# A two-layer graph network: GpSimd gathers all eight tiles of a chunk, instead of seven with the eighth picked by TensorE

**Trace summary.** One profiled execution on the slowest core, in us unless ns is written; L12 is line 12 of the kernel. 1 busy time (PEld: TensorE's weight loads), 2 busy tenths in 40 slices (PEclk: granted clock), 3 DMA queues, 4 the chain that ended last, 5 costly groups with the idle time before them and its releaser, 6 DMA issues.

```text
span 598.0 us, 13969 instructions
## 1 busy us (share of the span) xinstructions
PE 513.5 (86%) x4151; PEld 394.0 (66%) x4151; DVE 435.7 (73%) x1621; ACT 371.6 (62%) x662; POOL 377.6 (63%) x382
## 2 busy tenths in 40 slices
PE   4286998999989989879979988998988898699993
PEld 2065886888768768668768766876866676344532
DVE  6995898788748758666766775877576745879875
ACT  7566886788858858767867876775333333550054
POOL 6777777777777777777777777777777770000000
PEclk9997999899979989989999998999686967699998
DMA  7632554554435444343453453452235110000002
GB/s 143 141 76 49 119 116 109 116 116 110 111 81 115 107 103 116 84 118 75 118 118 83 110 118 71 120 121 62 48 70 101 26 25 7 0 1 1 2 1 54
DMA packets 89145, 48.75 MB, mean 82 GB/s; under 512 B 76253, under 2 KB 77668, under 8 KB 89070
## 3 DMA queue, kind: packets, MB, share of 16 engines
q1 hardware_dynamic: 75949, 35.40, 25.1%
q0 software_dynamic: 11968, 12.28, 10.5%
q10 hardware_dynamic: 1152, 0.16, 0.2%
HBM read 46.86 MB, written 0.93 MB: 80 GB/s over the span
## 4 chain that ended last, share of the span: by engine, by line
PE 49%; POOL 22%; issue 9%; DMA 8%; DVE 5%; ACT 2%; POOLq 0%; DVEq 0%; ACTq 0%
POOL rows L523 22%; PE ps L670 11%; PE ps L593 10%; PE ps L630 9%; DMA rows<-in_x,idx 8%; PE ps L849 6%; PE ps L615 4%; PE ps L854 2%; PE ps L609 2%; PE ps L599 1%; PE ps L882 1%; DVE pair L1282 1%; PE ps L620 1%; PE ps L888 1%; PE ps L579 0%
## 5 line engine op out<-in xcount | busy, mean ns | idle before, releaser
L523 POOL DMA_INDIRECT rows<-in_x,idx x374 | 376.3, 1006 | 115.8 <-issue 103.3
L670 PE MATMUL ps<-whot,rows 128*128 128x108 f32 x816 | 180.9, 306 | 37.6 <-DMA rows<-in_x,idx 35.9
L593 PE MATMUL ps<-pair,ohp 128*125 128x500 bf16 x416 | 171.9, 416 | 16.5 <-DVE ohp L1286 10.9
L670 PEld LDWEIGHTS ps<-whot,rows 128*128 128x128 f32 x816 | 141.6, 210 | 55.8 <-issue 39.5
L990 ACT CAST adj<-ps 125x500 f32 x208 | 123.0, 592 | 88.2 <-PE ps L599 72.0
L977 ACT ACTIVATE u<-u,own 128x768 uint8<-128x768 uint8 (+1 forms) x168 | 152.7, 959 | 32.5 <-DMA u<-codes_scratch 30.4
L1282 DVE TENSOR_SCALAR pair<-iota_h,comb 128x500 bf16<-128x500 int16 x416 | 128.4, 371 | 48.5 <-PE ps L599 46.8
L630 PE MATMUL ps<-xs,u 125*128 125x192 bf16 x1050 | 135.4, 254 | 0.9 <-issue 0.9
L630 PEld LDWEIGHTS ps<-xs,u 125*128 125x128 fp8e4 x1050 | 93.4, 104 | 25.3 <-issue 4.4
L1286 DVE TENSOR_SCALAR ohp<-iota_h,srcp 128x125 bf16<-128x125 int16 x416 | 108.5, 272 | 0.6 <-issue 0.6
L1297 DVE TENSOR_TENSOR agg<-agg,ps 128x24 f32 x416 | 74.6, 179 | 21.3 <-PE ps L615 17.2
(11 more groups left out here) (208 smaller groups left out, 372.0 us busy)
## 6 DMA issues: line engine op xcount, KB each, us to landing
u<-codes_scratch SPq DMA_DIRECT2D x42, 400.0 KB, 4.1
rows<-in_edge_attr SPq DMA_DIRECT2D x51, 256.0 KB
rows<-in_x,idx POOLq DMA_INDIRECT x374
x_now<-in_x SPq DMA_DIRECT2D x25, 31.2 KB
adj<-in_x SPq DMA_DIRECT2D x1, 700.0 KB
xs<-in_x SPq DMA_DIRECT2D x1, 700.0 KB
out<-u SPq DMA_DIRECT2D x3, 224.0 KB
adj<-in_edge_attr SPq DMA_DIRECT2D x1, 576.0 KB
```

The source lines that it names most:

```text
L523: pool.indirect_dma_start(rows[:, s, t, 0:C], None, x, bass.IndirectOffsetOnAxis(ap=idx[:, at:at + 1], axis=0)).then_inc(gathered[0][0] if ...
L593: return nc.tensor.matmul(m_ps[0:PN, bank_of(phase, g), 0:PAIRS], ohp[:, par, t, :], pair[:, par, t, :], start=(n == 0), stop=(n == GROUP ...
L670: last = nc.tensor.matmul(z_ps[:, half, at:at + ZW], rows[:, s, t, :], whot[:, par, t, :], start=True, stop=True)
```

**Timings so far.**

| what | value |
|---|---|
| time, median of 3 | 600.25 us (598.08 to 603.91) |
| the profiled execution | 599.81 us, span 598.0 us |
| TensorE busy | 513.5 us (86%) |
| TensorE weight loads | 394.0 us (66%) |
| VectorE busy | 435.7 us (73%) |
| ScalarE busy | 371.6 us (62%) |
| GpSimd busy | 377.6 us (63%) |
| mean granted clock of TensorE | 0.921 of full speed |
| chain that ended last | TensorE 49%, GpSimd 22%, issue 9%, DMA 8%, VectorE 5%, ScalarE 2% |

**Computes.**

```python
# layer 0: spline convolution; W is 8 x 64 x 64
B = zeros((E, 8)).at[arange(E)[:, None], idx].add(weights)      # from edge_attr_3
xj = x[src]                                                      # the gather
msg = (B[:, :, None] * xj[:, None, :]).reshape(E, 512) @ W.reshape(512, 64)
out = segment_sum(msg, dst) / maximum(cnt, 1)[:, None] + x @ root
x = layernorm(x + elu(batchnorm(out)))
# layer 1
agg = segment_sum(x[src] + edge_attr_64, dst)
x = layernorm(x + batchnorm(relu(agg @ W1 + b1) @ W2 + b2))
```

**Change tried.** GpSimd issues eight gathers for every chunk. TensorE's picks, the codes, the one-hots, the three-part copy of x, and the buffers, loads and semaphores for them go. The late buffers that shared memory with the copy of x get memory of their own, and one check of VectorE and ScalarE's wait for it (CHECKED) stand at another pair of chunks.

```diff
-    TAKEN = CH - 1
-    TAKE_FROM, TAKE_TO = SLOTS - 1, NCH - 2 * SLOTS + 1
-    SHARES = {t: range(NT * (t - 1) // 6, NT * t // 6) for t in range(1, 7)}
...
-        xs = sb("xs", [P, NT, PARTS * C], BF16)
-        late = xs[:, :, :].rearrange("p t c -> p (t c)").bitcast(F32)
+        late = sb("late", [P, NT * C + 12 * C])
...
-        CHECK_AT = N - HOTS // 2 - 3 * T
-        CHECKED = CHECK_AT // C
+        CHECK_AT = N - 3 * T
+        CHECKED = 4
...
# SyncE
-            for at in (slice(0, EVEN), slice(EVEN, PN)):
-                sp.dma_start(x_raw[at], node_major(x)[at]).then_inc(x_loaded, 16)
...
-                if taken_too:
-                    sp.wait_ge(taken, c - TAKE_FROM)
-                    sp.sem_inc(begun, 1)
-                    load_codes(c, s % 2)
...
# GpSimd, gather_chunk
-                for t in range(TAKEN if one_taken else CH):
+                for t in range(CH):
...
# TensorE
-            def take_rows(c, par, t):
-                if t == min(SHARES):
-                    pe.wait_ge(hots_ready, c - (TAKE_FROM - 1))
-                    if not isinstance(c, int) or c > TAKE_FROM:
-                        pe.wait_ge(taken_kept, c - TAKE_FROM)
-                    pe.sem_inc(begun, 1)
-                for j in SHARES[t]:
-                    last = nc.tensor.matmul(taken_ps, hots[par][:, j * P:(j + 1) * P], xs[0:PN, j, :],
-                                            start=(j == 0), stop=(j == NT - 1))
-                if t == max(SHARES):
-                    last.then_inc(taken, 1)
...
-                    if takes_next and t in SHARES:
-                        take_rows(i * SLOTS + (s + 1), prev, t)
...
-                        pe.wait_ge(gathered[s][half], second_half(i, c, s) if half else i * GATHERED + GATHERED)
+                        pe.wait_ge(gathered[s][half], i * GATHERED + GATHERED)
                         pe.wait_ge(zsb_ready, c * 2 + (half + 1))
-                    if one_taken and t == TAKEN:
-                        pe.wait_ge(taken_kept, c - (TAKE_FROM - 1))
...
# ScalarE, ahead of the chunks
-            act.wait_ge(src_taken_loaded, 16)
-            act.wait_ge(zero_ready, 4)
-            for j in range(NT):
-                last = nc.scalar.activation(above[:, j * P:(j + 1) * P], src_taken, ACT.Relu,
-                                            bias=tile_starts[0:TAKES, j:j + 1])
-            last.then_inc(prepared, 1)
-            act.wait_ge(prepared, ABOVE)
-            nc.scalar.activation(made, above, ACT.Relu, scale=-1.0, bias=top[0:TAKES, 0:1]).then_inc(prepared, 1)
-            act.wait_ge(prepared, CODES)
-            act.dma_start(codes_dram, made).then_inc(codes_stored, 16)
...
# ScalarE, in the chunks (four pieces each)
-                last = nc.scalar.activation(of, of, ACT.Abs_reciprocal_sqrt, bias=own[:, 0:1], scale=SHARP)
...
# VectorE
-            dve.wait_ge(prepared, CODES)
...
-                dve.wait_ge(taken, c - (TAKE_FROM - 2))
-                nc.vector.tensor_reduce(
-                    bass.AP(rows, offset=slot * (CH * P) + TAKEN * P, ap=[[SLOTS * CH * P, P], [1, C]]),
-                    taken_ps.rearrange("p (n c) -> p c n", n=PARTS), AX.X, ALU.add).then_inc(taken_kept, 1)
```

More of the change, by code:

```diff
@@ L76, in gnn_two_layers @@
     TPP = 2 * TPA
-    TAKEN = CH - 1
-    TAKE_FROM, TAKE_TO = SLOTS - 1, NCH - 2 * SLOTS + 1
-    TAKES = TAKE_TO - TAKE_FROM
     LEAD = 3
[L83 to L86, removed]
-    SHARES = {t: range(NT * (t - 1) // 6, NT * t // 6) for t in range(1, 7)}
-    PIECES = (range(0, 7), range(7, 13), range(13, 19), range(19, NT))
     HIGH_BITS = -0x0F0F0F10
@@ L98, in gnn_two_layers @@
     assert N - (T - FINAL * CH) * (WIN - 1) >= NE and 0 < NT - EARLY <= TPB
-    assert NCH % SLOTS == 0 and TAKE_TO <= NCH - SLOTS and TAKE_TO * CH * P <= E
+    assert NCH % SLOTS == 0
     assert 0 <= LASTROWS < TB and P == 2 * C and HID == P and FULL == T - 1 and GPC % MB == 0
@@ L157, in gnn_two_layers @@
         std = late[0:PN, LATE + 11 * C:LATE + 12 * C]
[L160 to L163, removed]
         u = sb("u", [P, N])
@@ L167, in gnn_two_layers @@
         xt = sb("xt", [C, PN])
[L168 to L173, removed]
-        tile_starts = sb("tile_starts", [P, NT])
-        top = sb("top", [P, 1])
-        own = sb("own", [P, 1])
-        own_i = sb("own_i", [P, 1], I32)
-        CHECK_AT = N - HOTS // 2 - 3 * T
-        CHECKED = CHECK_AT // C
+        tile_starts = sb("tile_starts", [P, NT])
+        CHECK_AT = N - 3 * T
+        CHECKED = 4
         check = u[:, CHECK_AT:CHECK_AT + 3 * T].rearrange("p (n t) -> p n t", n=3)
@@ L230, in gnn_two_layers @@
         x1_dram = nc.dram_tensor("x1_scratch", (N, C), F32).ap()
-        codes_dram = nc.dram_tensor("codes_scratch", (TAKES, HOTS), U8).ap()
         ps = ctx.enter_context(nc.psum_tensor("ps", [P, 8, 512], F32))
         z_ps, t_ps, m_ps = ps[:, 0:2, :], ps[:, 2:4, :], ps[:, 4:4 + MANY, :]
-        taken_ps = ps[:, 7, 0:PARTS * C]
         sum_banks = ps[:, 2:6, :]
@@ L245, in gnn_two_layers @@
         src_loaded, dst_loaded, ea3_loaded = sem("src_loaded"), sem("dst_loaded"), sem("ea3_loaded")
-        x_loaded, weights_loaded = sem("x_loaded"), sem("weights_loaded")
+        weights_loaded = sem("weights_loaded")
         late_loaded = sem("late_loaded")
[L248 to L253, removed]
         pool_step = sem("pool_step")
@@ L422, in load_x, with load_chunk @@
                 sp.dma_start(x_now[:, :], x[bass.ds(n * PN, PN), :]).then_inc(x_copied, 16)
-            def load_codes(c, par):
-                sp.dma_start(codes[par], codes_dram[bass.ds(c - TAKE_FROM, 1), :].to_broadcast([P, HOTS])
-                             ).then_inc(codes_loaded[par], 16)
             for s in range(SLOTS):
                 load_ea(s, s)
-            sp.wait_ge(codes_stored, 16)
-            load_codes(TAKE_FROM, TAKE_FROM % 2)
-            def load_chunk(i, s, taken_too=True):
+            def load_chunk(i, s):
                 c = i * SLOTS + s
@@ L437, in load_chunk @@
                     load_x(i * (SLOTS // STEP) + (s // STEP - 1))
-                if taken_too:
-                    sp.wait_ge(taken, c - TAKE_FROM)
-                    sp.sem_inc(begun, 1)
-                    load_codes(c, s % 2)
             for c in range(SLOTS, NCH - SLOTS):
-                load_chunk(c // SLOTS, c % SLOTS, taken_too=(c < TAKE_TO))
+                load_chunk(c // SLOTS, c % SLOTS)
             def load_counts(e, b):
@@ L456, in _ @@
             for s in range(SLOTS - 1):
-                load_chunk(NCH // SLOTS - 1, s, taken_too=False)
+                load_chunk(NCH // SLOTS - 1, s)
                 if s == 1:
@@ L460, in _ @@
                     load_counts(0, 2)
-            sp.wait_ge(taken, TAKES + 1)
-            sp.wait_ge(taken_kept, TAKES)
             for at in (slice(0, EVEN), slice(EVEN, PN)):
@@ L503, in _ @@
             nc.gpsimd.memset(ident[:, :], 0.0).then_inc(pool_step, 1)
-            nc.gpsimd.iota(own_i[:, :], pattern=[[0, 1]], base=-PN, channel_multiplier=1).then_inc(iota_ready, 1)
             nc.gpsimd.iota(iota_i[:, :], pattern=[[1, PAIRS]], base=0, channel_multiplier=0).then_inc(iota_ready, 1)
@@ L508, in _, with gather_chunk @@
                                     base=0, pattern=[[-1, P]], channel_multiplier=1).then_inc(ident_ready, 1)
-            def gather_chunk(r, n, in_step=True, last=False, one_taken=True):
+            def gather_chunk(r, n, in_step=True, last=False):
                 c, s = r * AHEAD + n, n % SLOTS
@@ L528, in _ @@
             for c in range(SLOTS):
-                gather_chunk(0, c, in_step=False, one_taken=(c >= TAKE_FROM))
+                gather_chunk(0, c, in_step=False)
             for c in range(SLOTS, NCH):
-                gather_chunk(c // AHEAD, c % AHEAD, last=(c == NCH - 1), one_taken=(c < TAKE_TO))
+                gather_chunk(c // AHEAD, c % AHEAD, last=(c == NCH - 1))
             def gather_again(of, layer):
@@ L644, in _, with chunk @@
             count_pairs(0, 0, 1, 0, phase_of(0)).then_inc(m_ready, 1)
-            def chunk(i, s, phase, next_phase, first=False, turns=True, one_taken=True, takes_next=True,
-                      sums_missed=False):
+            def chunk(i, s, phase, next_phase, first=False, turns=True, sums_missed=False):
                 c, par = i * SLOTS + s, s % 2
@@ L763, in last_chunk @@
                     else:
-                        pe.wait_ge(gathered[s][1], second_half(i, c - SLOTS, s) + STEP * 16)
+                        pe.wait_ge(gathered[s][1], i * GATHERED + STEP * 16)
                     products(ts, 1 - n)
@@ L770, in _ @@
             for s in range(SLOTS):
[L771 to L774, removed]
+                chunk(0, s, phase_of(s), phase_of(s + 1), first=(s == 0))
             for c in range(SLOTS, NCH - 1):
-                chunk(c // SLOTS, c % SLOTS, phase_of(c), phase_of(c + 1), turns=(c < NCH - STEP), one_taken=(c < TAKE_TO),
```

(77 more changed lines are left out.)

**Effect.** The kernel now needs 8.8% more time.

| | before | after |
|---|---|---|
| time, median of 10 | 601.43 us (598.08 to 607.25) | 652.85 us (651.18 to 656.61) |
| ratio | | 1.0878, 95% interval 1.0845 to 1.091 |
| span of the profiled execution | 598.0 us | 648.4 us |
| last gather starts | 493.1 us | 544.0 us |
| span left after that start | 104.9 us | 104.4 us |

The kernel became 51.4 us slower. The gathers end 51 us later, and what comes after them takes as long as before.

The account below looks back on a forecast made before the run. The prediction took GpSimd's gathers to bound the kernel: 600.25 us before, plus 53.8 us for 42 added gathers at 1.28 us, less 2 us, gave 652 us, range 642 to 661 us.

Parts of the forecast that it names:

- That GpSimd's gathers set the pace: Where the change acts, GpSimd's gathers bound the time: 374 of them, at least 1.25 us each with gap, mean pitch 1.31 us.
- The price of an added gather: On GpSimd, each of the 42 added gathers was priced at 1.28 us, 53.8 us in all.
- The 2 us taken off: Deduction of 2 us for start-up work that goes and gathers that now wait for TensorE and would not then.
- That the removed work would bring nothing: Removing 135.4 us of TensorE picks and 152.7 us of ScalarE one-hots was given no gain in the forecast sum.
- The stretch without picks as a sample of the kernel after: From 450 to 495 us the old kernel already ran eight gathers a chunk without picks: 34 in 43 us, 1.29 us each.
- That a lower clock may give back a few us, in the tail too: TensorE's clock, low for more of the time, may return a few of the 2 us deducted, also after the last gather.
- The other side that was priced: Rival: TensorE, 86% busy, paces the chunks and holds gathers back; a level 600 us needs 1.18 us a gather; chance 2 in 100.

**Why the prediction was right.**

The main cause is that GpSimd issues 42 more gathers, that each takes its 1.25 us of GpSimd, and that nothing overlaps them, as GpSimd runs one gather after the other from start to end. With the 42 gathers added to the kernel before and all of TensorE's picks left in place, the time was 652.94 us, against 652.85 us for the changed kernel and 601.43 us before. With neither the picks nor their gathers it was 603.61 us.

- **That GpSimd's gathers set the pace** was the first step, read from their idle time: almost all of it "issue", 0.3 us before each, and a mean pitch of 1.31 us from first to last. It held. In the changed kernel no gap between two gathers was longer than 0.31 us. Leaving one or two gathers out of 42 chunks of the changed kernel took the time down to 603.6 and 553.9 us; the kernel before, with one gather fewer in 42 chunks and all picks kept, took 548.0 us.
- **The price of an added gather** was put at 1.28 us, 53.8 us in all, less 2 us for start-up work and held-back gathers. Measured: the last gather moved by 51 us. The sum held within 1 us, its parts less well. The timelines show that a gather costs 0.95 us and a gap of 0.30 us, so 42 add 52.5 us. What gathers take beyond 0.95 us adds up to 21.2 us in the kernel before and 19.6 us in the changed one. Most of it falls on gathers that start while VectorE runs a product of 1.05 us, and there is one such product for each chunk, however many gathers there are. So the price of 1.28 us, which lets part of these longer gathers grow with their number, is 0.03 us too high. The 2 us taken off had nearly the right size (1.6 us) by luck, and the wrong reason: no gather had been held back by TensorE. How many gathers meet that product changes from run to run: with 332 to 416 gathers of whole rows, what they take beyond 0.95 us adds up to 18.7 to 28.2 us, and both ends of this range come from runs with 332.
- **That the removed work would bring nothing** was the step that decides the sign. It held and was even generous: without picks and without their gathers the kernel was 1.0051 times as long as before (1.0008 to 1.0094), not shorter. 135 us of TensorE and 153 us of ScalarE had been off the path that sets the end.
- **The stretch without picks as a sample of the kernel after** (45 us late in the kernel before, clock 0.75, 1.29 us a gather) was the best evidence. (33 gathers start there, 1.30 us apart; the 34th in the count had begun before.) The changed kernel looks like it all through: clock 0.73 to 0.77 from 75 to 450 us and 58 or 59 gathers in each 75 us.
- **That a lower clock may give back a few us, in the tail too**, did not show in the changed kernel: 104.4 us of span follow the start of the last gather, 104.9 before (the prediction had said about 104). The changed kernel's mean clock is 0.79 against 0.921; its float32 products take 370 ns instead of 306, and yet TensorE waits 91.4 us for gathered rows, up from 35.9. The slower matmuls fill time in which it would have waited. The Trainium skill, "TensorE: Matmul & The Clock Gate", Part 1, says that the clock has two levels, set by how busy the array has been of late; the trace agrees, with a clock of 0.98 where TensorE was busy for 72.1 of 75 us and 0.73 where it was busy for 60.1.
- **The other side that was priced**, TensorE at 86% busy being the true pace, would have needed gathers at 1.18 us. It is refuted by the kernel with the 42 gathers added and all picks kept: TensorE had its picks back and a mean clock of 0.903 instead of 0.79, and the time did not move.

The profile's own chain of the work that ended last did not show that the picks were off the path. In the kernel before it goes through them (L630) for 9% of the span:

```profile
POOL rows L523 22%; PE ps L670 11%; PE ps L593 10%; PE ps L630 9%; DMA rows<-in_x,idx 8%; PE ps L849 6%; PE ps L615 4%; PE ps L854 2%; PE ps L609 2%; PE ps L599 1%; PE ps L882 1%; DVE pair L1282 1%; PE ps L620 1%; PE ps L888 1%; PE ps L579 0%
```

The chain stays with an engine as long as that engine does not wait, and 34 of GpSimd's regular gaps of 0.3 us are put down to TensorE. A share of the chain is no price; that GpSimd never waited longer than its gap was the better sign.

How near TensorE was to being the pace in the kernel before is shown by leaving 42 of its gathers out and keeping the picks: TensorE ran full, 75.00 of 75 us at clock 1.00, the gathers still started 1.31 us apart on average, and the kernel took 548.0 us. So with seven gathers and one pick TensorE had room of about 50 us. Whether more picks would fit into it was not tested. The change moved work from the engine with room to the one without.

**What to carry to other kernels.**

Count the gaps before an instruction that repeats: if their length is the same everywhere and they wait for nothing, that engine is the pace even at 63% busy, while one at 86% may have room. Price work that is added there by its undisturbed pitch (1.25 us), not by the mean, when what lengthens some of the instructions comes from elsewhere at a count of its own. Look for a stretch of the old profile that already runs the new form; and don't take TensorE's waits for all its slack when its clock is below 1.00: with 42 gathers left out it gave 52 us where its waits for rows had been 35.9 us, as its clock rose.

**What the runs showed of the hardware.**

- An indirect gather keeps GpSimd busy by the instruction, not by what it moves. With 64 rows instead of 128 its median fell only from 947 to 903 ns, with half the bytes in each row it was 944 ns, and the gap of 0.3 us stayed. From these two sizes, an estimate: 0.86 us fixed and 0.7 ns for each row.
- A gather that starts while VectorE runs its 1.05 us product of float32 (128x864) ends 1.86 to 1.88 us after the start of that product, in all 35 cases of the changed kernel; one that is already running is not lengthened. It takes up to 1.8 us instead of 0.95.
- The Trainium skill, "Perfetto Trace Analysis", section "DMA Instruction — SWDGE (GPSIMD)", says that the interval shown for such a DMA ends when its descriptors are generated, not when the data has moved. The trace agrees: in the changed kernel the gather's median is 947 ns and its landing came 2.2 to 4.1 us after the issue.
- "DMA: Bandwidth & Descriptors" of the Trainium skill, section "Anatomy of one DMA — SWDGE (gpsimd) path", calls descriptor generation small and the completion latency the larger part of a DMA's fixed time. The second fits here: of 2.5 us (median) from the issue of a gather to its landing, 0.95 us are its time on GpSimd. But 0.95 us are not small for a stream of gathers: a landing takes 2.5 us and a gather starts every 1.25 us, so landings overlap with the next gathers, and the time on GpSimd sets the pace.
- TensorE's busy time hardly tells how much work it has: with 1050 of 4151 matmuls gone it fell only from 513.5 to 510.6 us, since the rest ran at a lower clock (mean 0.79 instead of 0.921; a float32 product 370 instead of 306 ns).
